# A cross-attention and int4 feed-forward block: group order and the spreading of the down scales

### What does this kernel compute?

```python
q, k, v = rope(norm(x) @ wq), rope(ctx @ wk), ctx @ wv      # 32 query heads, 8 key heads, 128 wide
w = softmax(where(mask, q @ k.T / sqrt(128), -1e9))
x = x + tanh(g_xattn) * ((w @ v) @ wo)
Wd = (down_q.reshape(512, 14, 128) * down_s[:, :, None]).reshape(512, 1792)   # int4 with scales, Wg and Wu alike
f = norm(x)
x = x + tanh(g_ffn) * ((silu(f @ Wg.T) * (f @ Wu.T)) @ Wd.T)
```

### Which lines change?

TensorE's spreads of the down scales are dropped. The row of scales is loaded to one partition by ScalarE's queue and spread by GpSimd with 14 broadcasts, into the memory that the gate and up weights take later, so each of their loads waits until the down tiles before it are scaled. The scaling moves to iterations 4 to 6 and behind the last group. The queries of group n go ahead of the scores of n-1, with two PSUM banks for the queries; the output product of n-3 comes whole, and the attention of n-2 behind it. There are 12 slots of query, key and value weights instead of 8, and 8 of output weights instead of 6; four groups are loaded first. The high and low parts of the output weights have one buffer and are made one iteration later; probabilities have two. The warm-up has 56 products instead of 40. The first gate and up tiles start by halves.

```diff
-QKV_SLOTS, WO_SLOTS = 8, 6
+QKV_SLOTS, WO_SLOTS = 12, 8
-GATE_UP_AFTER = (3, 5, 7, 8, 8, 8, 8)
+GATE_UP_AFTER = (5, 7, 8, 8, 8, 8, 8)
+SCALED = (0, 0, 0, 0, 2, 2, 2, 2)
-WARM_UP = 40
+WARM_UP = 56
...
+        down_s = gate_up_w[:].rearrange("p t r k o -> p t (r k o)").bitcast(F32)
...
-            load_qkv(0)
-            load_qkv(1)
-            load_qkv(2)
+            for g in range(4):
+                load_qkv(g)
             for g in range(KV):
                 load_wo(g)
-                if g + 3 < KV:
-                    load_qkv(g + 3)
-                if g < PAIRS:
-                    load_down(g)
+                if 1 <= g <= PAIRS:
+                    load_down(g - 1)
+                if g + 4 < KV:
+                    load_qkv(g + 4)
...
             act.dma_start(cT[:].rearrange("p k t -> p (k t)"), ctx_d).then_inc(ctx_in, 16)
+            act.dma_start(down_s[0:1, :, :].rearrange("p t o -> p (t o)"), down_s_d.rearrange("(a j) o -> a (j o)", a=1)).then_inc(down_s_in, 16)
             act.dma_start(ident[:], ident_d).then_inc(ident_in, 16)
-            act.dma_start(rope[:].rearrange("p a t -> p (a t)"), rope_d).then_inc(rope_in, 16)
...
-                nc.vector.tensor_tensor(down_w[:, t, :], ps_scale, down_w[:, t, :].bitcast(I32), ALU.mult).then_inc(down_scaled, 1)
+                nc.vector.tensor_tensor(down_w[:, t, :], down_s[:, t, :], down_w[:, t, :].bitcast(I32), ALU.mult).then_inc(down_scaled, 1)
...
                 mask_scores(g)
                 row_maximum(g)
+                if n < KV - 1:
+                    scale_some(SCALED[n])
+                    invert_sums(g)
...
             for half in HALVES:
                 invert_sums(KV - 1, half)
                 last_probs(half)
-            scale_down(FT - 1)
+            scale_some(FT - scaled[0])
...
             nc.gpsimd.memset(scores[:], MASKED).then_inc(filled, 1)
-            pool.wait_ge(kv_done, 1)
+            pool.wait_ge(down_s_in, 16)
+            for t in range(FT):
+                nc.gpsimd.partition_broadcast(down_s[:, t, :], down_s[0:1, t, :]).then_inc(scale_spread, 1)
+
+            pool.wait_ge(eps_set, 1)
+            nc.gpsimd.tensor_tensor(pool_out[:], eps[:], eps[:], ALU.add)
             pool.dma_start(mask[:], mask_d).then_inc(mask_in, 16)
...
                 pool.wait_ge(kv_done, GATE_UP_AFTER[j])
+
+                pool.wait_ge(down_scaled, 2 * j + 2)
                 load_gate_up(j)
...
             for n in range(1, KV):
                 keys_values(n)
+                if n < BY_PIECE:
+                    early_queries(n)
+                else:
+                    queries(n)
                 if n >= 2:
                     turn_probs(n - 2)
-                if n >= SCALE_LAG:
-                    spread_scales(2 * (n - SCALE_LAG))
-                if n >= 3:
-                    output_product(n - 3, HALVES[0])
-                if n >= 2:
+                score(n - 1)
+                if n == KV - 1:
                     attend(n - 2)
                 if n >= 3:
-                    output_product(n - 3, HALVES[1])
-                score(n - 1)
-                if n >= SCALE_LAG:
-                    spread_scales(2 * (n - SCALE_LAG) + 1)
-                queries(n)
+                    output_product(n - 3, ALL_HEADS)
+                if 2 <= n < KV - 1:
+
+                    attend(n - 2)
```

More of the change, by code:

```diff
@@ L34 @@
 HD = D // 2
-QKV_SLOTS, WO_SLOTS = 8, 6
+QKV_SLOTS, WO_SLOTS = 12, 8
 V_BUFFERS = 3
 SPLIT = 5
-GATE_UP_AFTER = (3, 5, 7, 8, 8, 8, 8)
-SCALE_LAG = 2
-LO_ROW = 32
+GATE_UP_AFTER = (5, 7, 8, 8, 8, 8, 8)
+SCALED = (0, 0, 0, 0, 2, 2, 2, 2)
+BY_PIECE = 3
 LAG = 3
-WARM_UP = 40
+WARM_UP = 56
 KEEP_CLOCK = 48
@@ L79, in build @@
         std, rstd, newton, neg_half_var = sb("std", [P, 1]), sb("rstd", [P, 1]), sb("newton", [P, 1]), sb("neg_half_var", [P, 1])
-        eps, table_out, zeros = sb("eps", [P, 1]), sb("table_out", [P, 4]), sb("zeros", [P, P], BF16)
+        eps, pool_out, table_out, zeros = sb("eps", [P, 1]), sb("pool_out", [P, 1]), sb("table_out", [P, 4]), sb("zeros", [P, P], BF16)
         raw_qkv, wo_w = sb("raw_qkv", [P, QKV_SLOTS, PIECE]), sb("wo_w", [P, WO_SLOTS, PIECE])
-        wo_hi, wo_lo = sb("wo_hi", [P, 2, WO_PIECES, PIECE], F32R), sb("wo_lo", [P, 2, WO_PIECES, PIECE], F32R)
+        wo_hi, wo_lo = sb("wo_hi", [P, WO_PIECES, PIECE], F32R), sb("wo_lo", [P, WO_PIECES, PIECE], F32R)
         by_cos, by_sin, qkT = sb("by_cos", [P, QKW]), sb("by_sin", [P, QKW]), sb("qkT", [P, 2, QKW])
         v = sb("v", [P, V_BUFFERS, DH])
-        scores, probs = sb("scores", [P, 2, REP, S]), sb("probs", [P, REP, S])
+        scores, probs = sb("scores", [P, 2, REP, S]), sb("probs", [P, 2, REP, S])
         neg_max, row_sum, inv_sum = sb("neg_max", [P, 2, REP]), sb("row_sum", [P, 2, REP]), sb("inv_sum", [P, 2, REP])
-        pT = sb("pT", [P, QW])
-        oT_hi, oT_lo, oT = sb("oT_hi", [P, 2, QW], F32R), sb("oT_lo", [P, 2, QW], F32R), sb("oT", [P, 2, QW])
+        pT = sb("pT", [P, 2, QW])
+        oT_hi, oT_lo, oT = sb("oT_hi", [P, QW], F32R), sb("oT_lo", [P, QW], F32R), sb("oT", [P, 2, QW])
         gate_up_w, gate_up_s = sb("gate_up_w", [P, FT, 2, KT, P], BF16), sb("gate_up_s", [P, FT, 2, KT])
         down_w = sb("down_w", [P, FT, D])
-        s_rows, s_parts, lo_hi = sb("s_rows", [P, D]), sb("s_parts", [P, D], F32R), sb("lo_hi", [P, D], F32R)
-        row_of = sb("row_of", [P, FT], F32R)
+        down_s = gate_up_w[:].rearrange("p t r k o -> p t (r k o)").bitcast(F32)
         fT_hi, fT_lo = sb("fT_hi", [P, KT, S], F16), sb("fT_lo", [P, KT, S], F16)
@@ L109, in build @@
         flat = ps[:, :, :].rearrange("p b c -> p (b c)")
[L110 to L118, removed]
+        ps_q = (ps[:, 1, :], ps[:, 2, :])
+        ps_k, ps_v = (ps[:, 0, 3 * DH:4 * DH], ps[:, 3, 0:DH]), (ps[:, 0, 0:DH], ps[:, 3, 3 * DH:4 * DH])
+        qk_from, k_block, q_block = (3 * DH, 8 * DH), (0, REP), (1, 0)
+        ps_s, ps_pT, ps_oT, ps_y, ps_idle = ps[:, 4, :], ps[:, 5, :], ps[:, 6, :], ps[:, 7, :], ps[:, 5, 0:P]
+        ps_last_s, ps_last_pT, ps_last_oT = (ps[:, 4, :], ps[:, 0, :]), ps[:, 1, :], (ps[:, 2, :], ps[:, 4, :])
+        ps_last_y = (ps[:, 3, 0:HD], ps[:, 0, 0:HD])
+        ps_xT = ps[:, 4, :].rearrange("p (k t) -> p k t", k=KT)
         ps_x1T = [ps[:, bank, 0:HK * S].rearrange("p (k t) -> p k t", k=HK) for bank in (1, 2)]
-        ps_gate_up = [ps[:, bank, :].rearrange("p (k t) -> p k t", k=KT) for bank in (4, 5, 6, 0, 3, 1)]
+        ps_gate_up = [ps[:, bank, :].rearrange("p (k t) -> p k t", k=KT) for bank in (4, 5, 6, 3, 0, 1)]
         ps_ffn = (ps[:, 7, 0:HD], ps[:, 2, 0:HD])
@@ L127, in build @@
         gate_up_in, down_in = [sem(f"gate_up_in{j}") for j in range(PAIRS)], [sem(f"down_in{j}") for j in range(PAIRS)]
-        s_rows_clear, s_hi_in, s_lo_in = sem("s_rows_clear"), sem("s_hi_in"), sem("s_lo_in")
-        s_parts_clear, s_lo_hi_done, s_parts_done, row_of_done = sem("s_parts_clear"), sem("s_lo_hi_done"), sem("s_parts_done"), sem("row_of_done")
-        scale_spread, down_scaled = sem("scale_spread"), sem("down_scaled")
+        down_s_in, scale_spread, down_scaled = sem("down_s_in"), sem("scale_spread"), sem("down_scaled")
         ln_step, zeros_set, eps_set, std_done = sem("ln_step"), sem("zeros_set"), sem("eps_set"), sem("std_done")
@@ L164, in raw_output_of, with output_of @@
             return wo_w[:, (g * WO_PIECES + h // HK) % WO_SLOTS, h % HK * D:(h % HK + 1) * D]
-        def output_of(w, g, h):
-            return w[:, g % 2, h // HK, h % HK * D:(h % HK + 1) * D]
+        def output_of(w, h):
+            return w[:, h // HK, h % HK * D:(h % HK + 1) * D]
         def columns(heads):
@@ L241, in _ @@
             standard_deviation(STATISTICS)
[L242 to L245, removed]
+            act.dma_start(rope[:].rearrange("p a t -> p (a t)"), rope_d).then_inc(rope_in, 16)
             act.wait_ge(x_turned, 1)
@@ L258, in weights_hi @@
                 act.wait_ge(wo_in[i % WO_SLOTS], 16 * (i // WO_SLOTS + 1))
-                nc.scalar.activation(wo_hi[:, g % 2, piece, :], wo_w[:, i % WO_SLOTS, :], ACT.Copy).then_inc(wo_hi_done, 1)
+                nc.scalar.activation(wo_hi[:, piece, :], wo_w[:, i % WO_SLOTS, :], ACT.Copy).then_inc(wo_hi_done, 1)
             def copy_probs(g, heads=ALL_HEADS):
[L262 to L266, removed]
+                act.wait_ge(p_turned, g + 1)
+                if g >= 2:
+                    act.wait_ge(o_done, g - 1)
+                nc.scalar.activation(pT[:, g % 2, columns(heads)], (ps_pT if g < KV - 1 else ps_last_pT)[:, columns(heads)], ACT.Copy).then_inc(pT_done, 1)
             def attended_hi(g):
                 act.wait_ge(o_done, g + 1)
-                nc.scalar.activation(oT_hi[:, g % 2, :], ps_oT, ACT.Copy).then_inc(oT_hi_done, 1)
+                nc.scalar.activation(oT_hi[:], ps_oT, ACT.Copy).then_inc(oT_hi_done, 1)
             def attended_plain(g, heads=ALL_HEADS):
@@ L277, in exponentials @@
```

(163 more changed lines are left out.)

### What does the profiler show before the change?

How to read it: one execution, slowest core, us unless ns; L and a number is a source line. 1 busy time by engine, 2 the same in 40 slices (tenths; PEclk the granted TensorE clock), 3 DMA queues, 4 the chain that set the end, 5 groups by cost and what they waited for, 6 DMA issues and landing times.

```text
span 146.5 us, 2667 instructions; the slowest of 8 cores (140.8 to 146.5 us)
## 1 busy us (share of the span) xinstructions
PE 128.8 (88%) x1004; PEld 113.0 (77%) x1004; DVE 92.5 (63%) x186; ACT 69.2 (47%) x205; POOL 14.8 (10%) x23
## 2 busy tenths in 40 slices
PE   7468959830899999999999999979999999999992
PEld 7467949520899798898898897965468899899981
DVE  2130365950928788788788788356914649997822
ACT  4005006740344466465475472172544569987710
POOL 3006000100000001000001005000000004534200
PEclk9968999995569999999999999999999999999999
DMA  4999979999999999999999999999700000000002
GB/s 79 263 301 309 304 252 329 346 313 199 315 365 303 370 311 290 302 198 291 370 306 365 289 232 340 211 158 161 133 0 0 4 2 0 7 0 4 0 0 72
DMA packets 8836, 29.64 MB, mean 202 GB/s; under 512 B 1084, under 2 KB 1596, under 8 KB 8824
## 3 DMA queue, kind: packets, MB, share of 16 engines
q1 hardware_dynamic: 7200, 25.17, 52.2%
q0 software_dynamic: 1136, 3.79, 16.6%
q10 hardware_dynamic: 488, 0.52, 1.6%
HBM read 32.88 MB, written 0.26 MB: 226 GB/s over the span
## 4 chain that ended last, share of the span: by engine, by line
PE 71%; DMA 17%; DVE 5%; ACT 3%; issue 1%; POOL 1%; SPq 1%; ACTq 0%; DVEq 0%
PE ps L625 14%; DMA down_w<-in_down_q 12%; PE ps L758 7%; PE ps L603 5%; DMA raw_qkv<-in_wqkv 5%; PE ps L605 5%; PE ps L751 5%; PE ps L648 4%; PE ps L674 4%; PE ps L635 3%; PE ps L669 3%; PE ps L667 3%; PE ps L668 3%; PE ps L589 3%; PE ps L614 3%; PE ps L656 2%
## 5 line engine op out<-in xcount | busy, mean ns | idle before, releaser
L625 PEld LDWEIGHTS ps<-xT,raw_qkv 128*128 128x128 f32 x224 | 28.5, 207 | 0.3
L625 PE MATMUL ps<-xT,raw_qkv 128*128 128x128 f32 x224 | 28.4, 290 | 0.0
L282 ACT ACTIVATE probs<-scores,neg_max 128x128 f32<-128x128 f32 x32 | 12.5, 390 | 21.9 <-DVE neg_max L441 21.9
L515 DVE SCALAR_TENSOR_TENSOR raw_qkv<-ps,gate_up_s,raw_qkv 128x128 f32<-128x128 f32 x56 | 15.4, 343 | 3.6 <-ACT raw_qkv L334 3.5
L334 ACT ACTIVATE raw_qkv<-ps,gate_up_s 128x128 f32<-128x128 f32 x56 | 15.0, 390 | 2.7 <-PE ps L751 2.7
L394 DVE TENSOR_TENSOR by_cos<-ps,rope 128x640 f32<-128x640 f32 x8 | 6.6, 825 | 13.3 <-PE ps L614 8.1
L397 DVE TENSOR_TENSOR by_sin<-ps,rope 64x640 f32<-64x640 f32 x16 | 13.2, 822 | 0.4
L751 PE MATMUL ps<-fT_hi,gate_up_w 128*128 128x128 f16 x112 | 13.1, 219 | 0.2 <-DVE raw_qkv L515 0.2
L410 DVE TENSOR_TENSOR wo_lo<-wo_w,wo_hi 128x1024 fp32r<-128x1024 f32 x10 | 12.2, 1220 | 1.7 <-ACT wo_hi L259 1.7
L751 PE MATMUL ps<-fT_lo,gate_up_w 128*128 128x128 f16 x112 | 13.1, 219 | 0.0
L420 DVE TENSOR_TENSOR down_w<-ps,down_w 128x512 f32<-128x512 f32 x14 | 9.6, 683 | 5.0 <-DMA down_w<-in_down_q 5.0
(11 more groups left out here) (78 smaller groups left out, 220.0 us busy)
## 6 DMA issues: line engine op xcount, KB each, us to landing
raw_qkv<-in_wqkv SPq DMA_DIRECT2D x24, 512.0 KB, 11.0
wo_w<-in_wo SPq DMA_DIRECT2D x16, 512.0 KB, 13.6
down_w<-in_down_q SPq DMA_DIRECT2D x7, 512.0 KB, 13.6
gate_up_w<-in_gate_up_q POOLq DMA_DIRECT2D x7, 512.0 KB, 11.2
cT<-in_ctx_t ACTq DMA_DIRECT2D x1, 256.0 KB, 6.0
x<-in_x SPq DMA_DIRECT2D x1, 256.0 KB, 5.8
y_out<-x SPq DMA_DIRECT2D x2, 128.0 KB, 1.7
rope<-in_rope ACTq DMA_DIRECT2D x1, 128.0 KB, 9.2
```

The costliest lines, as they stand in the source:

```text
L282: last = nc.scalar.activation(probs[:, h, :], scores[:, g % 2, h, :], ACT.Exp, bias=neg_max[:, g % 2, h:h + 1], accum_out=row_sum[:, g % 2 ...
L515: last = nc.vector.scalar_tensor_tensor(part, ps_gate_up[(4 * j + u) % len(ps_gate_up)][:, 2 + k, :], gate_up_s[:, 2 * j + tile, r, 2 + k: ...
L625: last = nc.tensor.matmul(ps_q[:, h * DH:(h + 1) * DH], queries_of(g, kt, h), xT[:, kt, :], start=(kt == 0), stop=(kt == KT - 1))
```

### How fast was the old version?

| what | before |
|---|---|
| median of 3 runs | 148.61 us (147.48 to 149.26) |
| profiled execution, its own time | 148.3 us |
| its span on the slowest core | 146.5 us (cores 140.8 to 146.5) |
| TensorE busy | 128.8 us (88%) |
| VectorE busy | 92.5 us (63%) |
| ScalarE busy | 69.2 us (47%) |
| GpSimd busy | 14.8 us (10%) |
| DMA queue of SyncE | 25.17 MB, 52.2% of 16 engines |
| DMA queue of GpSimd | 3.79 MB, 16.6% of 16 engines |

### Faster or slower?

The edit cost 7.3% of the run time.

The changed kernel takes 160.22 us (median of 159.06, 159.71, 160.72 and 173.04 us) where the kernel before took 148.94 us beside it (147.48 to 149.68 us). The ratio is 1.073, with a 95% interval of 1.063 to 1.084: it is slower by 7%.

The account below looks back on a forecast made before the run. From 19 to 94 us the prediction took the chain of waits through TensorE as the bound, except one long link, the down weights. About 5 us of early gain plus some 3 us later gave 148.6 - 8 = about 140 us, range 132 to 151.

Parts of the forecast that it names:

- the term for the mask's landing: GpSimd's queue before the first masking: mask behind the broadcasts, 0.7 us issue and 6.5 us landing, at 33 us, not about 19.
- 14 broadcasts of 1.27 us each: GpSimd's queue ahead of the mask's load: estimated from its own 128x512 operation, 18 us, from about 8 to 26 us.
- a dear broadcast or a load of code ahead of the first: GpSimd, slower side: broadcast of 2.2 us or more, or code load; mask near 46 us, time about 152 us; slower 0.22.
- from the turn of the probabilities to the keys of group 3: TensorE after the first masking: turn and scores take 1.3 us, so these keys start near 39 us, not 43.8 us.
- 3 us of gain in later groups and at the end: Later groups and the end: some 3 us from spreads removed there, added to about 5 us of early gain.
- the spreads: TensorE's queue: all 14 spreads of down scales go, some 0.24 us each, 3.4 us.
- the wait for the down weights: TensorE's queue behind a spread, down weights landing at 36.4 us and then scaled: a 5.6 us wait that goes.
- the low clock behind them: TensorE's queries after that wait: 5.85 us instead of 3.57 us, so 2.3 us of lost clock goes.
- The late loads of the gate and up weights: Feed-forward part: these loads wait for scaled tiles but are taken one after another, so no wait was expected.
- the removed part: TensorE's path: the 5.6 us wait, 2.3 us of lost clock and 3.4 us of spreads, about 11 us together.

### Why was the prediction wrong?

The prediction said 140 us, with a range of 132 to 151 us and 0.70 for faster; the measured time is 160.22 us. The main cause: the mask's load, which the first masking needs, stands in GpSimd's queue behind the 14 broadcasts and behind a small sum, and with the stretches that GpSimd spends between these kinds of operation the mask lands at 45.7 us instead of about 19 us. TensorE stands 24.2 us for the first probabilities. With those four small loads issued ahead of the broadcasts, and nothing else changed, the kernel took 138.5 to 140.5 us, a ratio of 0.943 (0.924 to 0.962) to the kernel before.

The step that failed is the term for the mask's landing, 33 us. The prediction took 14 broadcasts of 1.27 us each, from 8 to 26 us, and a landing at 33 us. The broadcasts were cheaper than that, 10.1 us for all. (It also counted the 0.7 us of the issue twice: the 6.5 us to the landing run from the start of the issue, 12.4 + 6.5 = 18.9 us before the change.) What was missing were two stretches in which GpSimd does nothing that the profile names: 8.8 us from the landing of the scales to the first broadcast, and 14.4 us from the last broadcast to the small sum ahead of the loads. The first did no harm to the forecast, since the broadcasts still ended at 24.4 us and not at 26 us. The second, which the prediction put at nothing, is larger than the whole miss, 45.7 - 33 = 12.7 us. The stretches go with the change from one kind of operation to another and not with the number of broadcasts: with one broadcast in place of 14 they lasted 12.2 us (from the last fill) and 12.0 us, and with the sum put behind the four loads the mask's load followed the last broadcast at once, the stretch of 13.7 us stood ahead of the sum, and the time was 146.0 to 146.7 us. What GpSimd does in a stretch is not recorded; that it fetches code is the likely reading, and no run shows it. The Trainium skill, in "GPSIMD Engine Reference", section 2.1 Instruction dispatch, says that the first call to a freshly loaded kernel also pays a load of code of approximately 6 us that shows as no instruction in the profile. That no instruction shows agrees with this trace. For the size the measurement decides: 5.8 us from the landing of the scales to the broadcast in the kernel with one of them, 8.8 us in the changed kernel, 12.0 us with the sum behind the loads, and 10 to 14 us on the way back to the sum. The DMA was over 0.9 busy in all these stretches, so no run shows how long they are beside an idle DMA.

The prediction named this side: a dear broadcast or a load of code ahead of the first would bring the mask to about 46 us and the time to about 152 us, as part of the 0.22 it gave to slower. The kind of cause was near, but that the mask landed at 45.7 us is luck: the broadcasts were not dear, the stretch ahead of the first did not delay their end past the forecast, and the stretch behind the last, which it did not name, made the landing late. The price of such a landing was too low by 8 us, as two more terms were mis-sized. First, from the turn of the probabilities to the keys of group 3 it counted 1.3 us, the turn and the scores; the trace shows 5.6 us, from 50.8 to 56.3 us. The attention, which in the new order stands ahead of these keys, was left out. VectorE's rotation of group 1 stands in its queue behind the masking of group 0 and ended only at 52.7 us, and after the wait TensorE worked at a granted clock of 0.50: scores 2.07 us instead of 0.89 us, attention 1.71 us instead of 0.86 us. With keys and values at 2.82 us instead of 1.78 us, that is 3.1 us more than one group later at full clock. Second, it counted 3 us of gain in later groups and at the end. Between the keys of group 4 and those of group 6 the changed kernel gains 0.9 us (20.7 us against 21.6 us), and from there to the end only 0.2 us: there the chain leaves TensorE and runs through VectorE, which in the last iteration splits the output weights and rotates two groups ahead of one masking. That reading of the end is from the trace; no run isolates it. What these terms weigh shows where the mask came nearly as forecast: with the sum put behind the four loads it landed at 34.5 us in an execution of 148.7 us, and the others took 146.0 to 146.7 us, not 140 us.

What held: the spreads, the wait for the down weights and the low clock behind them could be taken off TensorE's path. The 5.6 us wait did not come back, and with the four small loads ahead of the broadcasts the keys of group 3 started at 34.0 us instead of 43.7 us, 9.7 us earlier, and the span was 136.5 us instead of 146.5 us. The late loads of the gate and up weights cost nothing, as forecast: TensorE's list of waits has none for them. So the removed part was judged about right at about 11 us, and what was added decided the sign; no run takes the spreads away by themselves, so those 10 us belong to the whole of the change. Delaying the mask and the loads behind it in the old order took 164.1 and 165.9 us against 147.1 to 148.2 us, so the loss does not need the new order.

### What carries over to other kernels?

Read what else stands in the queue behind an operation that is moved to another engine: here a load of 64 KB, wanted at 18 us, stood behind work whose result was wanted at 76 us. Where GpSimd gets an operation such as this broadcast, issue the loads ahead of it, and put it and the first other operation behind it where nothing that follows is awaited soon. An operation that no trace shows yet has to be priced with the idle time ahead of it and behind it, and not by its busy time alone.

### What did the runs show of the hardware?

A broadcast of 512 floats from one partition to 128 took GpSimd 0.72 us each in a row of 14 (10.1 us in all), less than its sum of 128x512 outputs at 1.27 us. Over all cores of the profiled executions the first broadcast began 12.1 to 16.9 us after GpSimd's last fill, a time that holds the wait for the scales too (they landed at 5.5 us in the changed kernel, with the fill over at 1.7 us). Behind the last broadcast GpSimd was silent for 9.7 to 14.4 us ahead of its small sum, with 14 broadcasts or with one. Every such run has one change each way, so they do not tell a change of operation from the first use of one. A load needed no such stretch: it was issued from GpSimd at 27.59 us, in the run whose broadcasts began at 17.85 us and took 9.90 us.
